# Weight folds of a Swin block and a channel attention block as rows of shifts in four column tiles, instead of one matmul for each bias column

## The chip, the cores and the metric

One Trainium2 chip, eight cores. Each core runs the same program on one image of the batch of eight; the weights are repeated for every core, and the cores do not exchange anything. The metric is the device time of one execution in microseconds, that of the slowest core.

## The reference

The input is a batch of 8 images of 192 channels and 32x32 pixels in float32. Two residual blocks follow each other:

```python
x = x + _L0_conv_ref(_gn(x), ...)   # Swin block: shifted windows of 8x8, 8 heads, then an MLP 192 -> 768 -> 192 with gelu
x = x + _L1_conv_ref(_gn(x), ...)   # channel attention: 1x1 convolution to q, k, v, depthwise 3x3, attention over channels,
                                    # pooled values (1, 3, 5, 7), depthwise 3x3/5x5/7x7 of v, 1x1 projection
```

`_gn` is a group norm with 32 groups. Inside, each block begins with a layer norm over channels and a matrix product:

```python
win = layernorm(win, ln1_g, ln1_b)                 # (win - m) * rsqrt(v + EPS) * g + b
qkv = win @ qkv_w + qkv_b
h = layernorm(xh, ln2_g, ln2_b)
h = gelu(h @ mlp_w1 + mlp_b1) @ mlp_w2 + mlp_b2
xn = (x - mu) / sqrt(var + 1e-05) * ln_w + ln_b    # second block
qkv = einsum("bchw,oc->bohw", xn, w_qkv)
```

The shift of a layer norm can be folded through the matrix behind it: `(n * g + b) @ W + c = n @ (diag(g) W) + (b @ W + c)`. The vectors `b @ W` for qkv, W1 and the second block's qkv ("wl") are what this case calls the folds. They are computed on the chip in every run.

## The kernel before

Each engine has its own instruction stream, written by hand, with semaphores between them. For the first block (layer 0) the work is cut into steps, and three tables, `PE_STEPS`, `ACT_STEPS` and `DVE_STEPS`, give the order of the steps on TensorE (PE), ScalarE (ACT) and VectorE (DVE). A step is named by its kind and the half of the image: ("in", h) turns the normalised image into tokens on PE and takes token statistics on DVE, while ACT normalises the tokens (`nrm`); ("bk", h) turns them back into channels, ACT takes the upper part of each value (`up0`, `both1`) and DVE the rest (`low0`); ("k", h, j) and ("q", h, j) project; S, PT, O, OT and xh are scores, transposed probabilities, attention output, its transpose and the output projection; bk2, hid and out are the MLP. Weights are split in the same way into an upper and a lower part ("upper" on ACT, "lower" on DVE), so that float32 products are made of fast ones.

The eight PSUM banks are handed out in turn by the class `Banks` in the order of `PE_STEPS` (line 344), with ("gn", 1), the group sums of the second block, behind the last step. `claim` makes PE wait until the use before in the same bank has been taken; `wait_full` and `wait_taken` are the waits of the other side. The tokens of the second block, ("in2", hf, j), begin again at bank 0 (line 345), whatever came before.

`KEEP_CLOCK` (line 85) gives for some uses a number of dummy matmuls, identity by identity in the bank of the use, which PE does right after the claim and ahead of the use's own waits (`claim`, line 633). In the trace they read and write first_constants only: 2 ahead of the group sums of layer 0, 4 ahead of ("in", 0), 9 ahead of ("bk", 0), 10 ahead of the group sums of layer 1 and 10 behind them, ahead of ("in2", 0, 0).

The folds of before (`fold`, line 596) have the weights as stationary side and one column as moving side: for each 128 outputs two matmuls of one column, for channels 0 to 127 (`vec`) and for the other 64 (`shifts`, the "tail shifts", zero below partition 64). There are five such steps: qk (8 matmuls, behind the group sums), v (4) and w1 0 (6) between the transposes back of both halves, w1 1 (6) behind the attention output, wl (10) behind the last MLP step. The step ("fold", "proj") carries the bias of V through the projection and stays. DVE adds the given biases and keeps the results in `bias` and `vbias`.

The DMA queue (line 453) loads in order: the image, first_constants, wqkv, w1, late constants and the last projection rows, wl, and three small tables.

`group_sums` (line 641) waits for the statistics of DVE, `group_scales` on DVE and POOL makes scales, and ACT (line 1129) and DVE (line 1455) normalise the image. ACT's stream begins with the upper weights of wq, wk and wv (line 1124), which wait for wqkv.

Of the kernel before, what the change touches and what calls it, by code (L numbers as in the profile page):

```python
# [84 lines left out]
KEEP_CLOCK = {("gn", 0): 2, ("in", 0, 0): 4, ("bk", 0, 0): 9, ("gn", 1): 10, ("in2", 0, 0): 10,  # L85
# [14 lines left out]
def rolled_pieces(hf):  # L100
# [8 lines left out]
PE_STEPS = [("fold", "qk"), ("in", 0), ("in", 1), ("bk", 0), ("fold", "v"), ("fold", "w1", 0), ("bk", 1), ("k", 0, 0),  # L109
# [8 lines left out]
            ("out", 1, 0), ("fold", "wl")]  # L118
# [7 lines left out]
DVE_STEPS = [("fold", "qk"), ("lower", "wq"), ("lower", "wk"), ("in", 0), ("in", 1), ("bk", 0), ("fold", "w1", 0),  # L126
# [4 lines left out]
             ("hid", 0, 2), ("hid", 0, 3), ("hid", 0, 4), ("hid", 0, 5), ("bk2", 1), ("out", 0, 0), ("hid", 1, 0),  # L131
             ("hid", 1, 1), ("hid", 1, 2), ("hid", 1, 3), ("hid", 1, 4), ("hid", 1, 5), ("out", 0, 1), ("out", 1, 1),
             ("out", 1, 0), ("fold", "wl")]
# [74 lines left out]
def swin_and_channel_attention(nc, x, first_in, wqkv_in_d, w1_in_d, wl_in_d, late_in, wp1_in, pool_in, up_in, chmask_in, y):  # L208
    ctx = ExitStack()
    with ctx:  # L210
# [43 lines left out]
        table_probe = sb("table_probe", [128, 2])  # L254
        nb = sb("nb", [128, 2, BLK])
# [25 lines left out]
        pts = sb("probabilities_t", [128, 2, RG, HT], F32, l0a)  # L281
        wqkv_in = sb("wqkv_in", [128, 2, WQKV], F32, l0a)
# [79 lines left out]
        s_bias = sem("biases_folded")  # L362
# [90 lines left out]
        def _(sy):  # L453
# [138 lines left out]
        def _(pe):  # L592
# [3 lines left out]
            def fold(step):  # L596

                bank, what = ps.claim(pe, step), step[1]
                e1, e2, el = ((vec[:, v:v + 1], shifts[:, n:n + 1]) for n, v in enumerate((V_E1, V_E2, V_EL)))

                def column(parts, col, w, cols, e):
                    mm(bank[parts, col:col + 1], w[:, 0, cols], e[0], stop=False)
                    return mm(bank[parts, col:col + 1], w[:, 1, cols], e[1], start=False)

                whole = slice(0, 128)
                if what == "qk":
                    pe.wait_ge(s_shifts, 2)
                    pe.wait_ge(c_wqkv, 16)
                    for j in range(2):
                        cols = slice(128 * j, 128 * j + 128)  # L610
                        column(whole, j, wq_in, cols, e1)
                        last = column(whole, 2 + j, wk_in, cols, e1)
                if what == "v":
                    column(whole, 0, wv_in, slice(0, C0), e1)
                    last = column(slice(0, C1), 1, wv_in, slice(C0, C), e1)
                if what == "w1":
                    pe.wait_ge(c_w1, 16)
                    for m in range(3 * step[2], 3 * step[2] + 3):
                        last = column(whole, m, w1_in, slice(128 * m, 128 * m + 128), e2)
                if what == "wl":  # L620
                    pe.wait_ge(c_wl, 16)
                    for t in PROJ:
                        last = column(whole, t, wl_in, slice(128 * t, 128 * t + 128), el)
                if what == "proj":

                    pe.wait_ge(s_vbias, 1)
                    ps.wait_taken(pe, ("fold", "v"))
                    pe.wait_ge(c_late, 16 * N_LATE)
                    mm(bank[C1:C1 + 1, 0:C], vbias[:, 0:1], wp0, stop=False)
# [1119 lines left out]
```

## Time and profile before

| | us |
|---|---|
| median of 3 runs | 191.87 |
| lowest and highest run | 191.38, 193.82 |
| profiled execution | 193.32 |
| spans of its eight cores | 188.2 to 190.2 |
| mean granted TensorE clock of the cores | 0.968 to 0.987 |

The profile is that one execution. A span runs from the first to the last instruction of a core; between the span of the slowest core and the execution's own time lie 3.12 us. Starts are counted from the start of a core's span.
### The profile page before, as it was taken

Reading aid. Unit: us, or ns where it says so; the run is one execution under the profiler, and the core shown is the slowest. Engines: PE = TensorE matmul, PEld = TensorE weight load, DVE = VectorE, ACT = ScalarE, POOL = GpSimd, SP = SyncE. Lnnn points to the kernel's source line nnn. Section 1 sums busy time; section 2 is a strip of 40 time slices with the busy share of each in tenths; the row PEclk is TensorE's granted clock in tenths of the full one; section 3 lists DMA queues with packets and bytes.
Section 4 is the critical chain, followed back from the end, with each engine's and each line's share of the span. In section 5 each row is a group of like instructions: output and inputs, shape, how many; then the busy total and the mean of one; then the engine's idle time right before and its main releaser. Section 6 shows DMA issues by size and latency. Waiting matters only on the chain.

```text
span 189.9 us, 3842 instructions; the slowest of 8 cores (188.2 to 190.2 us)
## 1 busy us (share of the span) xinstructions
PE 172.0 (91%) x1454; PEld 126.2 (66%) x1454; DVE 139.1 (73%) x327; ACT 101.9 (54%) x212; POOL 78.3 (41%) x144
## 2 busy tenths in 40 slices
PE   0199899999999999999999789999999998999991
PEld 0198797789789988887898578874367333664220
DVE  0537956399988899697854838999999699939123
ACT  0086464527974968151003463679996977785000
POOL 8010599940803030006102700007997989970000
PEclk9999966999999999999999999999999999999998
DMA  4999100000000000000000000020219400000005
GB/s 135 287 319 306 45 5 0 5 0 3 3 0 3 0 3 0 0 2 0 0 3 0 0 0 0 3 66 3 59 40 203 98 3 2 0 0 0 0 0 166
DMA packets 2627, 8.38 MB, mean 44 GB/s; under 512 B 393, under 2 KB 542, under 8 KB 2610
## 3 DMA queue, kind: packets, MB, share of 16 engines
q1 hardware_dynamic: 2610, 8.15, 15.6%
q8 instruction: 11, 0.18, 0.4%
q14 instruction: 6, 0.05, 0.1%
HBM read 5.17 MB, written 0.79 MB: 31 GB/s over the span
## 4 chain that ended last, share of the span: by engine, by line
PE 78%; ACT 7%; DVE 7%; DMA 3%; issue 1%; POOL 1%; DVEq 0%; ACTq 0%
PE bank L594 70%; DMA X<-in_x 3%; PE bank L671 2%; PE bank L737 2%; DVE gst_n L1279 1%; DVE bst L1314 1%; PE bank L880 1%; ACT v_tokens L1018 1%; ACT nrm L1015 1%; PE bank L657 1%; DVE nc_tail L1341 1%; ACT hp L1207 1%; DVE image L1504 1%; DVE nc_lower L1341 1%; ACT q_tail L1018 1%
## 5 line engine op out<-in xcount | busy, mean ns | idle before, releaser
L594 PE MATMUL bank<-first_constants 128*128 128x128 f32 x108 | 15.3, 297 | 8.6 <-DMA first_constants<-in_first 8.6
L594 PEld LDWEIGHTS bank<-first_constants 128*128 128x128 f32 x108 | 13.9, 207 | 8.7 <-DMA first_constants<-in_first 8.6
L524 POOL TENSOR_TENSOR rs<-ve,neg_half 128x2 f32<-128x2 f32 x12 | 8.5, 705 | 25.5 <-DVE ve L1308 25.1
L575 POOL TENSOR_TENSOR image<-image,h 128x512 f32<-128x512 f32 x8 | 10.0, 1270 | 21.2 <-ACT h L1175 21.2
L1526 DVE SCALAR_TENSOR_TENSOR bank<-vt_padded,first_constants,bank 128x512 f32<-128x512 f32 x19 | 12.8, 744 | 0.0
L1097 ACT ACTIVATE hid<-bank,bias 128x512 f32<-128x512 f32 x12 | 8.1, 684 | 8.3 <-PE bank L594 8.1
L1504 DVE SCALAR_TENSOR_TENSOR image<-raw,first_constants,image 128x512 f32<-128x512 f32 x16 | 10.9, 745 | 0.1
L1015 ACT ACTIVATE h<-X,gnb,grs 128x512 f32<-128x512 f32 x2 | 1.5, 806 | 15.9 <-POOL gnb L517 15.9
L575 POOL TENSOR_TENSOR image<-image,hp 128x512 f32<-128x512 f32 x8 | 10.0, 1272 | 0.0
L585 POOL TENSOR_TENSOR hp_tail<-hp_tail,h 128x512 f32<-128x512 f32 x7 | 9.1, 1299 | 0.7
L594 PE MATMUL bank<-both,w1s 128*128 128x512 f32 x24 | 9.3, 390 | 0.0
L1504 DVE SCALAR_TENSOR_TENSOR bank<-raw,first_constants,bank 128x512 f32<-128x512 f32 x14 | 9.3, 751 | 0.0
L515 POOL TENSOR_TENSOR grs<-gve,neg_half 128x2 f32<-128x2 f32 x2 | 1.4, 707 | 18.0 <-DVE gve L1299 18.0
L1421 DVE TENSOR_TENSOR hid_lower<-hid,hid_upper 128x512 fp32r<-128x512 f32 x12 | 8.3, 693 | 0.4
L585 POOL TENSOR_TENSOR hp_tail<-hp_tail,hp 128x512 f32<-128x512 f32 x6 | 7.9, 1317 | 0.9 <-ACT hp L1207 0.2
L594 PE MATMUL bank<-raw_v,diag_v 64*64 64x512 f32 x36 | 7.9, 588 | 0.0
L594 PE MATMUL bank<-raw_v_swapped,diag_v 64*64 64x512 f32 x36 | 7.9, 588 | 0.0
L1385 DVE TENSOR_REDUCE mx<-bank 128x8 f32<-128x512 f32 x8 | 5.5, 685 | 3.3 <-PE bank L594 3.3
L594 PE MATMUL bank<-nc_tail,wls 128*128 128x512 f32 x20 | 7.8, 391 | 0.0
L594 PE MATMUL bank<-up,w1s 128*128 128x512 f32 x24 | 7.5, 395 | 0.0
L1279 DVE BATCH_NORM_STATS2 gst_n<-X 128x6 f32<-128x512 f32 (+1 forms) x4 | 2.5, 676 | 6.7 <-DMA X<-in_x 6.7
L594 PE MATMUL bank<-nc_upper,wls 128*128 128x512 f32 x20 | 6.4, 402 | 0.9 <-DVE nc_tail L1341 0.9
(278 smaller groups left out, 532.8 us busy)
## 6 DMA issues: line engine op xcount, KB each, us to landing
late_constants<-in_late SPq DMA_DIRECT2D x1, 996.0 KB
w_in<-in_w SPq DMA_DIRECT2D x1, 768.0 KB, 10.2
wqkv_in<-in_wqkv SPq DMA_DIRECT2D x1, 704.0 KB, 7.8
wl_in<-in_wl SPq DMA_DIRECT2D x1, 640.0 KB, 14.1
v_edges<-v_padded SPq DMA_DIRECT2D x2, 315.0 KB, 5.3
v_edges<-v_padded SPq DMA_DIRECT2D x2, 288.0 KB, 3.7
X<-in_x SPq DMA_DIRECT2D x1, 512.0 KB, 5.9
out_y<-X SPq DMA_DIRECT2D x2, 256.0 KB, 2.1
```

What stands on the lines that cost most here:

```text
L524: chain.done(gp.tensor_tensor(rs[:, h, own], ve[:, h, own], neg_half[:, own], ALU.pow))
L575: gp.tensor_tensor(dst, dst, image(products[n % RING]), ALU.add).then_inc(taps_kq, 1)
L585: gp.tensor_tensor(acc, acc, products[n % RING], ALU.add).then_inc(products_added, 1)
L594: return pe.matmul(dst, lhsT, rhs, start=start, stop=stop, skip_group_check=True)
L671: last = pe.transpose(both[kt][0:n, 128 * blk:128 * blk + 128], src[:, hf, blk, cols], ident)
L737: last = pe.transpose(bank[:, cols], sp[:, h, r, cols], ident)
L1097: act.activation(hid[:, n % GELU_RING, :], ps.wait_full(act, step)[:, :], ACT.Gelu, bias=bias[:, 4 + m:5 + m]).then_inc(ps.freed(step), 1)
L1279: chain.done(dve.bn_stats(gst_n[0:n, k, j, :], src[:, HT * j:HT * j + HT]))
L1385: chain.done(dve.tensor_reduce(mx[:, h, r, :], bank, AX_X, ALU.max))
L1421: dve.tensor_tensor(hidl[:, h, m, :], own, hidu[:, h, m, :].bitcast(F32), ALU.subtract).then_inc(hidl_ready, 1)
L1504: op = dve.scalar_tensor_tensor(dst, pix, vec[:, col:col + 1], acc, ALU.mult, ALU.add)
L1526: op = dve.scalar_tensor_tensor(dst, pix, w, acc, ALU.mult, ALU.add)
```

## The change

The folds are turned round. ACT first makes `shift_rows`, 32 equal columns of shifts for each of the three layer norms and both groups of channels. With these as stationary side (128x32) and the weights as moving side, one step ("folds", 0) computes all fold rows: three tiles of 32 columns take 512 columns of wqkv, w1 and wl, and a fourth takes what is left of w1 (256), wl (128) and V (128), all in one bank, at partitions 0, 32, 64 and 96. It waits for wqkv, w1 and wl. DVE copies the bank to `folded`. The step ("biases", 0) spreads four pieces of 128 columns into bias columns: `folded` is the stationary side, four columns of the identity the moving one; the last 64 outputs of V are folded as before. DVE adds the given biases in nine small steps. The five old fold steps are gone.

With it, the load of wl moves ahead of the late constants, the dummies ahead of ("bk", 0) go from 9 to 1, and since there are three PSUM uses fewer, the bank of each later use of layer 0 changes.

```diff
-KEEP_CLOCK = {("gn", 0): 2, ("in", 0, 0): 4, ("bk", 0, 0): 9, ("gn", 1): 10, ("in2", 0, 0): 10,
+KEEP_CLOCK = {("gn", 0): 2, ("in", 0, 0): 4, ("bk", 0, 0): 1, ("gn", 1): 10, ("in2", 0, 0): 10,
...
-PE_STEPS = [("fold", "qk"), ("in", 0), ("in", 1), ("bk", 0), ("fold", "v"), ("fold", "w1", 0), ("bk", 1), ("k", 0, 0),
+PE_STEPS = [("in", 0), ("in", 1), ("folds", 0), ("bk", 0), ("bk", 1), ("biases", 0), ("k", 0, 0),
...
+            sy.dma_start(wl_in[:, :, :], wl_in_d).then_inc(c_wl, 16)
             sy.dma_start(late[:, :], late_in).then_inc(c_late, 16)
             sy.dma_start(wp1[:, :], wp1_in).then_inc(c_late, 16)
-            sy.dma_start(wl_in[:, :, :], wl_in_d).then_inc(c_wl, 16)
...
+            def fold_rows(step):
+
+                bank = ps.claim(pe, step)
+                pe.wait_ge(s_rows, 2)
+                pe.wait_ge(c_wqkv, 16)
+                pe.wait_ge(c_w1, 16)
+                pe.wait_ge(c_wl, 16)
+                for kt in range(2):
+                    for j, (n, w) in enumerate(((0, wqkv_in), (1, w1_in), (2, wl_in))):
+                        mm(bank[32 * j:32 * j + 32, :], shift_rows[:, n, kt, :], w[:, kt, 0:512], start=(kt == 0), stop=(kt == 1))
+                    mm(bank[96:128, 0:256], shift_rows[:, 1, kt, :], w1_in[:, kt, 512:768], start=(kt == 0), stop=(kt == 1))
+                for at, n, src in ((256, 2, wl_in[:, :, 512:640]), (384, 0, wv_in[:, :, 0:C0])):
+                    for kt in range(2):
+                        last = mm(bank[96:128, at:at + 128], shift_rows[:, n, kt, :], src[:, kt, :], start=(kt == 0), stop=(kt == 1))
+                last.then_inc(ps.filled(step), 1)
+
+            def spread_biases(step):
+
+                bank = ps.claim(pe, step)
+                ps.wait_taken(pe, ("folds", 0))
+                for c in range(4):
+                    mm(bank[:, 4 * c:4 * c + 4], folded[:, 128 * c:128 * c + 128], ident[:, 0:128:32])
+                mm(bank[0:C1, 16:17], wv_in[:, 0, C0:C], vec[:, V_E1:V_E1 + 1], stop=False)
+                mm(bank[0:C1, 16:17], wv_in[:, 1, C0:C], shifts[:, 0:1], start=False).then_inc(ps.filled(step), 1)
...
             act.wait_ge(c_first, 16)
+            copy(shift_rows[:, :, 0, :], vec[:, V_E1:V_EL + 1:V_E2 - V_E1].unsqueeze(2).broadcast_to([128, 3, 32])).then_inc(s_rows, 1)
+            act.wait_ge(s_shifts, 2)
+            copy(shift_rows[:, :, 1, :], shifts[:, :].unsqueeze(2).broadcast_to([128, 3, 32])).then_inc(s_rows, 1)
             for what in ("wq", "wk", "wv"):
                 upper_weights(what)
...
+                if kind == "folds":
+                    dve.tensor_copy(folded[:, :], ps.wait_full(dve, step)[:, :]).then_inc(ps.freed(step), 1)
+                if kind == "biases":
+                    biases(step)
```

On PE, from the group sums of layer 0 to the transposes back of the first half, there stand before:

```order
4 L594 MATMUL bank<-gst,first_constants 128x2 x3
5 L594 MATMUL bank<-first_constants,wqkv_in 128x1 [waits wqkv_loaded,tail_shifts_ready,zeros_set]
...
12 L594 MATMUL bank<-tail_shifts,wqkv_in 128x1
13 L594 MATMUL bank<-first_constants 128x128 x4
14 L657 MATMUL bank<-first_constants,g 128x128 [waits g1_ready,g0_ready]
...
19 L660 MATMUL bank<-first_constants,g 128x64 x4
20 L594 MATMUL bank<-first_constants 128x128 x9
21 L671 MATMUL bank<-first_constants,nrm 128x128 [waits bank2_free]
```

and in the changed kernel:

```order
4 L596 MATMUL bank<-gst,first_constants 128x2 x3
5 L596 MATMUL bank<-first_constants 128x128 [waits zeros_set]
6 L596 MATMUL bank<-first_constants 128x128 x3
7 L658 MATMUL bank<-first_constants,g 128x128 [waits g1_ready,g0_ready]
...
12 L661 MATMUL bank<-first_constants,g 128x64 x4
13 L596 MATMUL bank<-wqkv_in,shift_rows 32x512 [waits w1_loaded,wl_loaded,wqkv_loaded,shift_rows_ready]
14 L596 MATMUL bank<-w_in,shift_rows 32x512
...
22 L596 MATMUL bank<-wqkv_in,shift_rows 32x128 x2
23 L596 MATMUL bank<-first_constants 128x128
24 L672 MATMUL bank<-first_constants,nrm 128x128 [waits bank1_free]
```

The eight column folds ahead of the first transposes are gone, and twelve matmuls on row folds stand where eight of nine dummies were, behind a wait for three loads.

On PE, at the turn from layer 0 to layer 1 (gst are the group statistics, h0 and h1 the normalised image of layer 1), there stand before, with the banks' numbers:

```order
428 L594 MATMUL bank2<-tail_shifts,wl_in 128x1
429 L594 MATMUL bank3<-first_constants 128x128 [waits bank3_free]
430 L594 MATMUL bank3<-first_constants 128x128 x9
431 L594 MATMUL bank3<-gst,first_constants 128x2 [waits group_sums_ready]
432 L594 MATMUL bank3<-gst,first_constants 128x2 x3
433 L594 MATMUL bank0<-first_constants 128x128 [waits bank0_free]
434 L594 MATMUL bank0<-first_constants 128x128 x9
435 L657 MATMUL bank0<-first_constants,h0 128x128 [waits h1_ready,h0_ready,bank1_free]
```

and in the changed kernel:

```order
409 L596 MATMUL bank7<-hid_lower,w2_upper 128x512 x6
410 L596 MATMUL bank0<-first_constants 128x128 [waits bank0_free]
411 L596 MATMUL bank0<-first_constants 128x128 x9
412 L596 MATMUL bank0<-gst,first_constants 128x2 [waits group_sums_ready]
413 L596 MATMUL bank0<-gst,first_constants 128x2 x3
414 L596 MATMUL bank0<-first_constants 128x128 [waits bank0_free]
415 L596 MATMUL bank0<-first_constants 128x128 x9
416 L658 MATMUL bank0<-first_constants,h0 128x128 [waits h1_ready,h0_ready,bank1_free]
```

The ten folds of wl (the last of them is the first row of before) are gone, and the sums now stand in bank 0, the bank that the second ten dummies claim.

## Rows read from the trace of the kernel before

**Rows 1.** Spans of the cores, with mean granted clock.
```profile
core 3: 190.2 us, clock 0.987
core 7: 190.1 us, clock 0.968
```
**Rows 2.** Timeline of PE, core 3: start us, us, engine, line, operation, count, [idle before].
```profile
9.66 1.87 PE L594 MATMUL bank<-gst,first_constants 128*128 128x2 f32 x8
11.39 0.57 PE L594 MATMUL bank<-first_constants,wqkv_in 128*128 128x1 f32 x2
...
14.81 2.05 PE L594 MATMUL bank<-first_constants 128*128 128x128 f32 x8
16.66 1.06 PE L657 MATMUL bank<-first_constants,g 128*128 128x128 f32 x4
...
19.92 4.10 PE L594 MATMUL bank<-first_constants 128*128 128x128 f32 x18
23.86 1.04 PE L671 MATMUL bank<-first_constants,nrm 128*128 128x128 f32 x8
24.73 0.28 PE L594 MATMUL bank<-first_constants,wqkv_in 128*128 128x1 f32 x2
...
26.85 1.81 PE L671 MATMUL bank<-first_constants,nrm 128*128 128x128 f32 x8
28.31 1.20 PE L594 MATMUL bank<-up,wk 128*128 128x512 f32 x2
```
**Rows 3.** Timelines of ACT, POOL and DVE, core 3, first 30 us.
```profile
10.52 1.28 ACT L1034 ACT_TABLE_LOAD   x1 [10.52 <-DMA wqkv_in<-in_wqkv]
...
14.11 2.62 ACT L1015 ACTIVATE g<-X,gnb,grs 128x448 f32<-128x448 f32 x6
...
21.06 1.72 ACT L1015 ACTIVATE nrm<-bank,nb,rs 128x192 f32<-128x192 f32 x4 [3.40 <-DVE gtok L1320]
...
25.78 1.71 ACT L1015 ACTIVATE nrm<-bank,nb,rs 128x192 f32<-128x192 f32 x4
...
13.27 0.20 POOL L517 TENSOR_TENSOR gnb<-gnm,grs 128x2 f32<-128x2 f32 x1
...
18.16 0.63 DVE L1314 BATCH_NORM_STATS2 bst<-bank 128x6 f32<-128x192 f32 x2 [1.06 <-PE bank L660]
```
**Rows 4.** Windows of core 3: busy time of each engine, then PEclk, DMA share, GB/s.
```profile
28.00:29.00 1.00, 1.00 (x6) 0.83 (x4) 0.04 (x1) 0.73 (x3) 1.00 (x5) 0.50 0.00 0
```
**Rows 5.** Matmuls in tiles: timeline of core 3, and group of the page.
```profile
151.00 7.15 PE L594 MATMUL bank<-v_edges,diag_edges 128*64 128x512 f32 x32
...
L594 PE MATMUL bank<-raw_v,diag_v 64*64 64x512 f32 x36 | 7.9, 588 | 0.0
L594 PE MATMUL bank<-raw_v_swapped,diag_v 64*64 64x512 f32 x36 | 7.9, 588 | 0.0
```
**Rows 6.** DMA, core 3: the issue of wl, and us from issue to landing (last number).
```profile
4.47 0.81 SPq L461 DMA_DIRECT2D wl_in<-in_wl  x1
...
wl_in<-in_wl SPq DMA_DIRECT2D x1, 640.0 KB, 14.8
```
**Rows 7.** Timelines of DVE and PE, core 3, around the third W1 fold.
```profile
61.53 0.62 DVE L1398 TENSOR_TENSOR on<-bank,rden 128x192 f32<-128x192 f32 x2
...
62.01 0.31 PE L757 MATMUL bank<-first_constants,on 128*128 128x128 f32 x1
```
**Rows 8.** Timelines of PE and DVE, core 3, at the turn to layer 1.
```profile
94.59 0.28 PE L594 MATMUL bank<-first_constants,wl_in 128*128 128x1 f32 x2
...
96.74 2.48 PE L594 MATMUL bank<-first_constants 128*128 128x128 f32 x20
99.06 0.95 PE L594 MATMUL bank<-gst,first_constants 128*128 128x2 f32 x8
...
102.79 0.63 PE L657 MATMUL bank<-first_constants,h 128*128 128x128 f32 x4 [0.45 <-ACT h L1015]
...
97.54 0.16 DVE L1286 TENSOR_TENSOR gst<-gst,gsq 128x2 f32<-128x2 f32 x1
...
100.43 0.16 DVE L1297 TENSOR_TENSOR gve<-bank,gsq 128x2 f32<-128x2 f32 x1
```
**Rows 9.** Timeline of PE, core 7, at the same turn.
```profile
99.26 4.21 PE L594 MATMUL bank<-first_constants 128*128 128x128 f32 x20
103.31 0.60 PE L657 MATMUL bank<-first_constants,h 128*128 128x128 f32 x4
```

More of the change, by code:

```diff
@@ L117 @@
             ("hid", 1, 1), ("hid", 1, 2), ("hid", 1, 3), ("hid", 1, 4), ("hid", 1, 5), ("out", 0, 1), ("out", 1, 1),
-            ("out", 1, 0), ("fold", "wl")]
+            ("out", 1, 0)]
 ACT_STEPS = [("in", 0), ("bk", 0), ("in", 1), ("bk", 1), ("upper", "w1"), ("qk", 0), ("upper", "wl"), ("S", 0, 3),
@@ L281, in swin_and_channel_attention @@
         pts = sb("probabilities_t", [128, 2, RG, HT], F32, l0a)
+        folded = sb("folded_rows", [128, 512], F32, l0a)
         wqkv_in = sb("wqkv_in", [128, 2, WQKV], F32, l0a)
@@ L598, in fold @@
                 bank, what = ps.claim(pe, step), step[1]
[L599 to L623, printed above, removed]
                 if what == "proj":
-                    pe.wait_ge(s_vbias, 1)
-                    ps.wait_taken(pe, ("fold", "v"))
+                    ps.wait_taken(pe, ("biases", 0))
                     pe.wait_ge(c_late, 16 * N_LATE)
@@ L687, in l0 @@
                     fold(step)
+                if kind == "folds":
+                    fold_rows(step)
+                if kind == "biases":
+                    spread_biases(step)
                 if kind == "in":
@@ L1090, in l0 @@
                     if (h, m) == (0, 0):
-                        for i in range(2):
-                            ps.wait_taken(act, ("fold", "w1", i))
                         act.wait_ge(s_split, split_at("w1"))
@@ L1146, in _ @@
                 if hf == 1:
-                    ps.wait_taken(act, ("fold", "wl"))
                     for due in PROJ_EARLY:
@@ L1345, in fold @@
                 bank, what = ps.wait_full(dve, step), step[1]
-                if what == "v":
-                    dve.tensor_tensor(vbias[:, 0:1], bank[:, 0:1], vec[:, V_VB:V_VB + 1], ALU.add).then_inc(s_vbias, 1)
-                    dve.tensor_tensor(vbias[0:C1, 1:2], bank[0:C1, 1:2], vec[0:C1, V_VB + 1:V_VB + 2], ALU.add).then_inc(ps.freed(step), 1)
-                if what == "qk":
-                    chain.done(dve.tensor_tensor(bias[:, 0:2], bank[:, 0:2], vec[:, V_QB:V_QB + 2], ALU.add))
-                    dve.tensor_tensor(bias[:, 2:4], bank[:, 2:4], vec[:, V_KB:V_KB + 2], ALU.add).then_inc(ps.freed(step), 1)
-                    chain.wait()
-                    dve.tensor_scalar(bias[:, 0:2], bias[:, 0:2], HD ** -0.5, None, ALU.mult).then_inc(s_bias, 1)
-                if what == "w1":
-                    m = 3 * step[2]
-                    dve.tensor_tensor(bias[:, 4 + m:7 + m], bank[:, m:m + 3], vec[:, V_B1 + m:V_B1 + m + 3], ALU.add).then_inc(ps.freed(step), 1)
-                if what == "wl":
-                    dve.tensor_copy(bias[:, 10:15], bank[:, 0:5]).then_inc(ps.freed(step), 1)
                 if what == "proj":
@@ L1361, in fold, with biases @@
                     dve.tensor_tensor(wp1[C1:C1 + 1, :], bank[C1:C1 + 1, 0:C], wp1[C1:C1 + 1, :], ALU.add).then_inc(ps.freed(step), 1)
+            def biases(step):
+                bank = ps.wait_full(dve, step)
+                rows = bank[:, 0:16].rearrange("p (c j) -> p j c", j=4)
+                chain.done(dve.tensor_tensor(bias[:, 0:2], rows[:, 0, 0:2], vec[:, V_QB:V_QB + 2], ALU.add))
+                dve.tensor_tensor(bias[:, 2:4], rows[:, 0, 2:4], vec[:, V_KB:V_KB + 2], ALU.add)
+                dve.tensor_tensor(bias[:, 4:8], rows[:, 1, :], vec[:, V_B1:V_B1 + 4], ALU.add)
+                dve.tensor_tensor(bias[:, 8:10], rows[:, 3, 0:2], vec[:, V_B1 + 4:V_B1 + 6], ALU.add)
+                dve.tensor_copy(bias[:, 10:14], rows[:, 2, :])
+                dve.tensor_copy(bias[:, 14:15], rows[:, 3, 2:3])
+                dve.tensor_tensor(vbias[:, 0:1], rows[:, 3, 3:4], vec[:, V_VB:V_VB + 1], ALU.add)
+                dve.tensor_tensor(vbias[0:C1, 1:2], bank[0:C1, 16:17], vec[0:C1, V_VB + 1:V_VB + 2], ALU.add)
+                chain.wait()
+                dve.tensor_scalar(bias[:, 0:2], bias[:, 0:2], HD ** -0.5, None, ALU.mult).then_inc(ps.freed(step), 1)
             def l0(step):
@@ L1366, in l0 @@
                     fold(step)
+                if kind == "folds":
+                    dve.tensor_copy(folded[:, :], ps.wait_full(dve, step)[:, :]).then_inc(ps.freed(step), 1)
+                if kind == "biases":
+                    biases(step)
                 if kind == "lower":
```

12 lines of the change are left out of this document (6 added, 6 removed), and 6 rows, old and new, of tables (DVE_STEPS, PE_STEPS).

## The prediction

> **What bounds the kernel now.** I read the cores' spans first. The eight cores lie within 2 us and the slowest, core 3, spans 190.2 us [rows 1]; all that follows is read on core 3 unless another core is named. The profiled execution took 193.32 us, so 3.12 us lie outside its span; the median of the three runs is 191.87 us, 1.45 us below the profiled one. I work out a difference on the span, set it against 193.32 and carry the same difference to the median.
>
> Then the timeline of PE with what released each stretch. PE is hardly ever idle, but not always useful: rows that read and write only first_constants are the dummies of KEEP_CLOCK. Three places count.
>
> First, the front. PE does the group sums at 9.66, the eight column folds of Q and K until 14.81, four dummies, and only at 16.66 the first transposes, which then take until 19.92 for both halves. Nine dummies follow until 23.86, the transposes back, the folds of V and half of W1 until 26.85, transposes again, and the first K projection at 28.31 [rows 2]. Beside it stand ACT, POOL and DVE [rows 3]: the scales are ready at 13.47 (13.27 + 0.20), ACT starts the normalised image only at 14.11, because it came from a table load that stood behind the arrival of wqkv, and DVE starts the token statistics at 18.16 after 1.06 us of idle time.
>
> The clock is the second thing. Nine dummies take 4.10 us at 19.92, ten take 2.48 us at 96.74 [rows 2, 8]: the first stand at 1.2 GHz, although the clock column does not say so that early. It reads 0.50 again from 28 to 29 us, when K is projected [rows 4]; ahead of that PE did transposes and folds.
>
> Third, the turn to the next layer. Its statistics are ready on DVE at 97.70 (97.54 + 0.16), but PE does the group sums at 99.06, when the folds of wl and ten dummies are through. From there the chain runs PE, DVE, POOL, ACT and the transposes start at 102.79; the ten dummies behind the sums lie beside it [rows 8].
>
> **The front.** ACT's table load (1.28 us) now stands behind first_constants instead of wqkv, and two copies of 96 columns follow. ACT would come to the image at 14.11 - 1.28 = 12.83, before the scales; so it starts at 13.5, 0.6 us sooner. The first half needs two of its six pieces, about 1.1 of the 2.62 us: 14.6. PE is there already, since its eight folds (14.81 - 11.39 = 3.42 us, 0.43 each at 1.2 GHz) are gone. Transposes of both halves: 14.6 to 17.9. DVE was free at 17.1 and loses three small bias steps, 0.2 us: statistics start at 16.9, 1.2 us sooner, and ACT's normalised tokens end at 21.06 + 1.72 - 1.2 = 21.6.
>
> Now the row folds, at 17.9. Each of three column tiles has two matmuls of 512 columns, the fourth the same number in six pieces. A matmul in f32 is two instructions. No row of before has four tiles of 128x32. The nearest: 128x64 in two tiles, 32 instructions in 7.15 us, is 0.45 us for each pair side by side; 64x64 in four tiles, 72 instructions in about 7.9 us, is 0.44 us for each four [rows 5]. So four tiles side by side cost 4 x 0.44 = 1.8 us at 2.4 GHz, 2.2 us if the fourth tile's last four matmuls stand behind the others, and 3.5 to 4.4 us at 1.2 GHz. One after another, six matmuls of 512 columns, two of 256 and four of 128 make 2 x (3 x 0.87 + 0.44) + 4 x 0.22 = 7.0 us at 2.4 GHz and 14 at 1.2. I take 3.2 us, mostly at the lower level: end at 21.1. With the dummies cut from nine to one, the transposes back wait for ACT and end at 22.0, where they ended at 24.73.
>
> The Trainium skill ("TensorE: Matmul & The Clock Gate", Part 3) reports three column tiles of 512 columns at 2.38 times one, not three times. By that rule the folds would take about 2.2 us at 2.4 GHz; the trace disagrees for two tiles of full height, which run at 1.9 of 2, and the sum is the same since ACT ends later.
>
> wl must have landed by 17.9. Before, it was issued at 4.47 and landed 14.8 us later, at 19.3, behind 996 KB that now come after it [rows 6]. I take it as landed; at worst the folds start 1.4 us later, of which 0.5 us are covered by ACT. The DVE copy of the folded rows (0.7 us) stands between statistics and the lower parts, where DVE waits anyway.
>
> From the end of those transposes to the first K projection it was 28.31 - 24.73 = 3.58 us, a chain through ACT (copies and 1.71 us of normalising [rows 3]) that hid the ten folds between them. That cover stays, but the new step is not under it: four selections and two short columns come behind the second transposes, 2.2 us at 0.43 each at 1.2 GHz, 1.2 us at 0.21 (24.73 to 26.85 for ten folds). K starts at 22.0 + 3.6 + 2.2 = 27.8 against 28.31. If the clock holds it is 26.8, and the projections at half speed go as well, worth another 1.2 us: -2.7. The other bound is +1.2: K starts sooner, but the low level lasts one more stretch. I take **-0.3**, next to the row, since what stands ahead of K (transposes, short matmuls, a wait) is of the kind that stood there when the clock was at 0.50. Of the 5.7 us that PE is spared ahead of the transposes back, nearly all is given back by that chain and by the clock.
>
> **The middle.** Three folds of W1 (1.36 us) go from between the last attention products and the transposes at 62.01. They hid DVE's division, which ends at 62.15 [rows 7]. The first transposes can go 0.7 us sooner, the second pair cannot; **-0.3**, bounds -0.5 and 0. The DVE steps of the folds, 0.15 us each, were in idle time.
>
> **The turn.** Without the folds of wl (2.15 us) the dummies end at 96.7 + 2.3 - 2.15 = 96.9, and the statistics are what is late: DVE, without its fold step, is done at 97.4. Sums at 97.45 instead of 99.06: -1.6. But the banks move: the dummies behind the sums now claim bank 0, the one that holds the sums, and wait until DVE has taken them, 100.59 - 99.06 = 1.53 us after their start. The dummies then end 1.53 + 2.4 = 3.9 us after it, where the transposes started after 3.73: +0.2. Queued behind them are all transposes of the layer. So **-1.4** if the clock holds.
>
> PE now has one gap of some 0.6 us ahead of the sums and one behind them, and the dummies stand further apart. Core 7 shows the price: its clock fell between folds and dummies there, ten dummies took 4.21 us and its transposes started at 103.31, although the core had been ahead of core 3 [rows 9]. Bounds: 0, and 1.8 us for ten dummies at 0.21 instead of 0.12 for each instruction plus 0.5 for slow transposes, 2.3. The slowest of eight cores counts, so I take **+1.3** of it.
>
> **Sum:** -0.3 - 0.3 - 1.4 + 1.3 = -0.7. Profiled 193.32 - 0.7 = 192.6; median 191.87 - 0.7 = **191.2 us**. A measurement of this kernel tells about 2% (3.8 us) from no change, so this is within it.
>
> **Rivals.** *The clock holds* at both places: front -2.7, middle -0.3, turn -1.4, less 1 us as the slowest core has not all of it: -3.4, 188.5 us. For it: the folds of one column were weak work and are gone, the row folds are dense. Against: the clock column at K, on every core.
>
> *The wait behind the group sums costs more than the folds gave* (slower). The ten dummies wait for DVE, the clock falls in the gaps on the slowest core, and they take 4.2 us: end at 99.0 + 4.2 = 103.2, slow transposes 0.5 more, against 102.79: +0.9. The middle takes off 0.3, and a front whose low clock lasts a little longer adds 0.3: +0.9, 192.8 us. It decides where those dummies take over 3.9 us. For it: core 7. Against: seven cores held through it, but with less of a gap.
>
> *The tiles run one after another:* the folds take 7.0 to 14 us from 17.9; with the clock rising on the way about 9.5, end at 27.4 instead of 21.1, hidden up to 21.6. K comes 5.8 us later than in my front, though at full clock (-1.2): +4.6 - 0.7, about 195.8 us. Against it: both rows of 5. *The change does not do what it says:* wl lands after 19.3 and the folds only replace the dummies: front 0 to +0.9, 192.1 us.
>
> **Chances.** Forecast 0.50, clock holds 0.14, slower at the turn 0.27, tiles one after another 0.05, wl late 0.04. Forecast's own range 190.3 to 192.3. The range of 8 in 10 takes in the slower rival and most of the first: 189.2 to 193.5. Faster by over 2% (below 188.0) needs the first rival and more: 0.06. Slower by over 2% (above 195.7) needs the tiles in a row: 0.05. Within: 0.89.
>
> **What would show it.** Right: image on ACT at 13.5, transposes at 14.6, row folds starting near 17.9 and ending before 21.6 with four tiles' starts close together, K near 27.8 with the clock at 0.50; sums 0.1 us behind DVE's statistics; an idle gap of 0.6 us behind them. Wrong: K before 27 at full clock (too careful), folds over 5 us (tiles), a clock of 1.00 on all cores from 96 to 103 (the +1.3 falls away), or a slowest core set by something past 103 us, which I take as moved as a whole.

## The result

| | us |
|---|---|
| before, median (lowest to highest run) | 192.19 (191.38 to 194.05) |
| changed, median (lowest to highest run) | 193.33 (192.56 to 193.97) |
| changed, profiled execution | 193.97 |

Each kernel ran 20 times. The ratio of changed to before is 1.0046, with a 95% interval of 1.0024 to 1.0069: slower by 0.9 us (the medians differ by 1.14), where 0.7 us faster was forecast. That is far below the 2% bound, but it has the other sign, and it lies nearest to the rival "the wait behind the group sums costs more than the folds gave" (192.8 us). As the next sections show, that rival had the sign right and only part of the place. Medians here are over all executions of a kernel; a few of them, in the experiments, took up to 25 us longer with the cores of one die at a lower clock, and the ratios, which are of means, leave those out.

### The profile page after: what moved, and what is told of

Its sections match the earlier page's. It is cut to its first block, busy times and chain, and to the rows that moved or that the text cites. A ratio compares the mean times of both kernels' runs of the same rounds, so it can differ in the third digit from the quotient of the medians.

```text
span 192.0 us, 3747 instructions; the slowest of 8 cores (185.3 to 192.0 us)
## 1 busy us (share of the span) xinstructions
PE 169.0 (88%) x1406; PEld 121.1 (63%) x1406; DVE 139.8 (73%) x329; ACT 102.2 (53%) x214; POOL 78.3 (41%) x144
## 4 chain that ended last, share of the span: by engine, by line
PE 73%; ACT 9%; DVE 8%; DMA 5%; issue 1%; SPq 1%; POOL 0%; DVEq 0%; ACTq 0%
PE bank L596 65%; DMA wqkv_in<-in_wqkv 5%; PE bank L672 2%; PE bank L742 2%; PE bank L658 1%; PE bank L885 1%; ACT v_tokens L1023 1%; ACT nrm L1020 1%; PE bank L661 1%; DVE nc_tail L1346 1%; ACT hp L1212 1%; DVE image L1514 1%; DVE nc_lower L1346 1%; DVE bst L1419 1%; ACT q_tail L1023 1%
## 5 line engine op out<-in xcount | busy, mean ns | idle before, releaser
L596 PEld LDWEIGHTS bank<-first_constants 128*128 128x128 f32 x92 | 14.0, 235 | 10.2 <-DMA first_constants<-in_first 9.0
L526 POOL TENSOR_TENSOR rs<-ve,neg_half 128x2 f32<-128x2 f32 x12 | 8.5, 707 | 25.8 <-DVE ve L1313 25.4
L1020 ACT ACTIVATE qT<-bank,bias 128x512 f32<-128x512 f32 x4 | 2.8, 689 | 8.7 <-PE bank L596 8.7
## 6 DMA issues: line engine op xcount, KB each, us to landing
wl_in<-in_wl SPq DMA_DIRECT2D x1, 640.0 KB, 12.9
```

The lines of the kernel that those rows point to most:

```text
L526: chain.done(gp.tensor_tensor(rs[:, h, own], ve[:, h, own], neg_half[:, own], ALU.pow))
L596: return pe.matmul(dst, lhsT, rhs, start=start, stop=stop, skip_group_check=True)
L1020: return act.activation(dst, src, ACT.Identity, bias=shift, scale=scale)
```

## The profile after

The spans come first again. Where the slowest core spanned 190.2 us [rows 1], it is now core 2 with 192.0 us, but core 1 needs only 185.3. A spread of 6.7 us between cores that do the same work is new. It is no accident of this execution: over the 20 runs, the 160 spans of single cores fall into three groups by their mean granted clock. 23 at 0.997 or 0.998 last 185.1 to 187.3 us, 53 at 0.977 to 0.979 last 187.7 to 189.1, and 84 at 0.968 to 0.970 last 189.5 to 192.0. The slowest core of every run is one of the third group.

```profile
core 1: 185.3 us, clock 0.997
core 2: 192.0 us, clock 0.970
```

The timeline of PE, core 2, up to the first K projection, with the columns of [rows 2]:

```profile
10.00 1.71 PE L596 MATMUL bank<-gst,first_constants 128*128 128x2 f32 x8
...
15.54 1.11 PE L658 MATMUL bank<-first_constants,g 128*128 128x128 f32 x4 [1.91 <-ACT g L1020]
...
18.86 1.06 PE L596 MATMUL bank<-wqkv_in,shift_rows 128*32 128x512 f32 x1
18.86 1.06 PE L596 MATMUL bank<-w_in,shift_rows 128*32 128x512 f32 x1
18.87 1.06 PE L596 MATMUL bank<-wl_in,shift_rows 128*32 128x512 f32 x1
18.88 1.06 PE L596 MATMUL bank<-w_in,shift_rows 128*32 128x256 f32 x2
...
22.43 0.80 PE L596 MATMUL bank<-first_constants 128*128 128x128 f32 x2
23.02 1.22 PE L672 MATMUL bank<-first_constants,nrm 128*128 128x128 f32 x8
26.18 1.82 PE L672 MATMUL bank<-first_constants,nrm 128*128 128x128 f32 x8 [1.94 <-ACT nrm L1020]
27.79 1.71 PE L596 MATMUL bank<-first_constants,folded_rows 128*128 128x4 f32 x8
...
29.95 1.22 PE L596 MATMUL bank<-up,wk 128*128 128x512 f32 x2
```

Four tiles' first matmuls start within 0.02 us of each other, so the tiles do run side by side, and the whole step takes 22.43 - 18.86 = 3.57 us. Ahead of it, PE waits 1.91 us for ACT. Behind it stands what the old folds and dummies used to fill: 1.94 us of idle time for the normalised tokens. Then the biases, with nothing beside them: 29.95 - 27.79 = 2.16 us on the path to K. K starts at 29.95, where it started at 28.31 [rows 2].

Beside it, the timeline of ACT, core 2, as [rows 3]. ACT now comes to the image from the upper weights of wq, wk and wv, of which those of wq waited for wqkv until 12.11:

```profile
12.11 0.91 ACT L1039 ACTIVATE wq<-wqkv_in,gammas 128x256 fp32r<-128x256 f32 x2 [2.66 <-DMA wqkv_in<-in_wqkv]
...
14.41 2.61 ACT L1020 ACTIVATE g<-X,gnb,grs 128x448 f32<-128x448 f32 x6
```

The windows of core 2, with the columns of [rows 4], show how long the low clock lasts: it is at 0.50 from 28 to 29 us, as before, and still at 0.50 from 32 to 33 us, where the kernel before was back at 1.00 on every core, and again at the turn:

```profile
28.00:29.00 1.00, 1.00 (x7) 1.00 (x6) 0.70 (x2) 1.00 (x4) 1.00 (x5) 0.50 0.00 0
...
32.00:33.00 1.00, 1.00 (x4) 0.81 (x3) 0.45 (x1) 0.00 (x0) 1.00 (x5) 0.50 0.00 0
...
102.00:103.00 1.00, 1.00 (x7) 1.00 (x6) 0.45 (x1) 0.45 (x1) 0.82 (x6) 0.50 0.00 0
```

wl is issued at 3.35 and lands 12.9 us later, at 16.2, well ahead of the folds at 18.86 (it was 19.3 [rows 6]):

```profile
3.35 0.79 SPq L461 DMA_DIRECT2D wl_in<-in_wl  x1
...
wl_in<-in_wl SPq DMA_DIRECT2D x1, 640.0 KB, 12.9
```

The timeline of PE at the turn, first core 2, then core 1:

```profile
96.70 2.40 PE L596 MATMUL bank<-first_constants 128*128 128x128 f32 x20
99.62 1.05 PE L596 MATMUL bank<-gst,first_constants 128*128 128x2 f32 x8 [0.52 <-DVE gst L1291]
101.31 4.13 PE L596 MATMUL bank<-first_constants 128*128 128x128 f32 x20 [0.64 <-DVE gve L1302]
105.24 0.63 PE L658 MATMUL bank<-first_constants,h 128*128 128x128 f32 x4
```

```profile
94.55 1.05 PE L596 MATMUL bank<-gst,first_constants 128*128 128x2 f32 x8 [0.52 <-DVE gst L1291]
96.24 2.50 PE L596 MATMUL bank<-first_constants 128*128 128x128 f32 x20 [0.64 <-DVE gve L1302]
98.58 0.60 PE L658 MATMUL bank<-first_constants,h 128*128 128x128 f32 x4
```

Both cores have the same two gaps, 0.52 us ahead of the sums and 0.64 behind. On core 1 the ten dummies behind take 2.50 us and the transposes start 4.03 us after the sums. On core 2 they take 4.13 us, and the transposes start 5.62 us after the sums. Cores 0, 3, 4, 5, 6 and 7 go as core 2 (5.27 to 5.65 us). Before, core 3 needed 3.73 us [rows 8], and core 7 alone fell [rows 9].

From the start of those transposes to the end, each core of both profiled executions takes 86.7 to 87.8 us, so what happens ahead of them sets the span. The slowest core of each, from stage to stage:

| start of, us | before, core 3 | changed, core 2 | stage's difference |
|---|---|---|---|
| group sums, layer 0 | 9.66 | 10.00 | +0.34 |
| first scores | 35.24 | 37.55 | +1.97 |
| first hidden layer of the MLP | 66.27 | 68.37 | -0.21 |
| group sums, layer 1 | 99.06 | 99.62 | -1.54 |
| transposes of layer 1 | 102.79 | 105.24 | +1.89 |
| end of span | 190.2 | 192.0 | -0.65 |

No work of the change lies behind the last row. The granted clock of core 3 before reads 0.81 from 126 to 129 us, and that of core 2 after reads 1.00 there. Cores 0 to 3 before need 87.4 to 87.8 us for this stage, cores 4 to 7 only 86.7 to 86.8. The spans in the table differ by 1.8 us, more than the kernels do: over the runs that the ratio takes in the slowest core's span is 191.35 us on average, against 190.0 for the kernel before in the runs beside the first experiments.

## The experiments

Every kernel below ran beside the kernel before on the same chip, and ratios are to it. The theory was that the front loses through the uncovered biases and the low clock at K, and the turn through the two gaps around the sums; the rivals were that the tiles, the early load of wl or the missing dummies cost the time.

### One: the bank of the sums

```diff
-        ps.add(range(8), [("gn", 0)] + [use for step in PE_STEPS for use in step_uses(step)] + [("gn", 1)])
+        ps.add(range(8), [("gn", 0)] + [use for step in PE_STEPS for use in step_uses(step)])
+        ps.add((3,), [("gn", 1)])
```

> The changed kernel, but the group sums of layer 1 stand in bank 3 as before, so that the ten dummies behind them no longer wait for DVE. Theory (that wait opens a second gap and the clock falls there on seven of eight cores): the dummies follow the sums at once, the clock reads 1.00 around 100 us on most cores, sums to transposes takes 3.7 us instead of 5.6, and the slowest core ends 1.5 to 2 us sooner than in the changed kernel, about 0.995 times the kernel before. Rival (the gap ahead of the sums alone does it): the clock still falls on most cores, sums to transposes stays over 4.5 us, and the time stays that of the changed kernel, about 1.005.

Measured: 191.68 us against 192.17, ratio 0.9958 (0.9938 to 0.9979). Timeline of PE, core 4, at the turn:

```profile
99.06 1.05 PE L597 MATMUL bank<-gst,first_constants 128*128 128x2 f32 x8 [0.52 <-DVE gst L1292]
99.98 2.48 PE L597 MATMUL bank<-first_constants 128*128 128x128 f32 x20
102.90 0.63 PE L659 MATMUL bank<-first_constants,h 128*128 128x128 f32 x4 [0.44 <-ACT h L1021]
```

With the sums in bank 3 the dummies follow them at once, take 2.48 us, and the transposes start 3.84 us after the sums, on all eight cores. The gap ahead of the sums is still there (0.52), and no core falls at the turn. The bank cost 1.65 us of 193.33, and without it the change is a small gain, 0.4% with an interval of 0.2 to 0.6.

### Two: the bank alone, in the kernel before

```diff
+        ps.add((0,), [("gn", 1)])
```

> The kernel before, but with the group sums of layer 1 in bank 0 instead of 3, so that the ten dummies behind them wait for DVE, and nothing else. Theory (two gaps near each other, ahead of the sums and behind them, let the clock fall; the kernel before has its ten folds of wl and no gap ahead): one gap of 0.6 us behind the sums costs 0.2 to 0.3 us, sums to transposes 4.0 us on most cores, the clock at 1.00 on at least five cores, about 1.002 times the kernel before. Rival (the gap behind the sums is enough by itself): sums to transposes 5 us or more on most cores and about 1.007.

Measured: 192.62 us against 192.58, ratio 1.0000 (0.9979 to 1.0020). Timeline of PE, core 3:

```profile
97.37 2.48 PE L595 MATMUL bank<-first_constants 128*128 128x128 f32 x20
99.68 0.95 PE L595 MATMUL bank<-gst,first_constants 128*128 128x2 f32 x8
101.27 2.50 PE L595 MATMUL bank<-first_constants 128*128 128x128 f32 x20 [0.64 <-DVE gve L1298]
103.61 0.60 PE L658 MATMUL bank<-first_constants,h 128*128 128x128 f32 x4
```

The same gap of 0.64 us behind the sums, but none ahead, as the folds of wl still cover DVE. The transposes start 3.93 us after the sums, and the clock reads 1.00 there on all eight cores. So the gap behind alone costs 0.2 us, as the prediction had it. In these two kernels either gap alone left every core at 1.00; in the changed kernel both stand there, one from the bank, one from the folds that went, and seven cores fell. Both gaps are not the only way to a low clock: core 7 of the kernel before fell with neither [rows 9], and experiment eight has seven such cores.

### Three: the biases under the chain

```diff
-("bk", 0), ("bk", 1), ("biases", 0), ("k", 0, 0),
+("bk", 0), ("biases", 0), ("bk", 1), ("k", 0, 0),
```

and the same in DVE's table.

> The changed kernel, but the spreading into bias columns stands between the transposes back of the two halves, as the old folds did, instead of behind the second. Theory (2.2 us of matmuls came out from under ACT's chain onto the path): from the second transposes to the first K projection 2.2 us less, K starts near 26.5 on the cores where it was 28.7 to 29.9; half of that or more reaches the end, about 1.000 times the kernel before. Rival (the start of K is not what decides, the clock is: K sooner means more K at 1.2 GHz): K starts 2 us sooner but the scores start less than 1 us sooner, 1.003 or more.

Measured: 190.79 us, ratio 0.9918 (0.9884 to 0.9952). Timeline of PE, core 2:

```profile
23.52 1.16 PE L596 MATMUL bank<-first_constants,folded_rows 128*128 128x4 f32 x8 [1.06 <-DVE folded_rows L1375]
...
25.13 1.97 PE L672 MATMUL bank<-first_constants,nrm 128*128 128x128 f32 x8
26.75 1.20 PE L596 MATMUL bank<-up,wk 128*128 128x512 f32 x2
```

The biases now stand where PE idled 1.94 us, and K starts at 26.75 instead of 29.95 on this core (25.1 to 27.05 over the eight). That is more than the 2.16 us of the step, and the gain is larger than expected (0.9918, where 1.000 was): on four of the cores the clock at K is not low at all, where it was one. The edit and the clock are not told apart here. The turn is untouched: six cores fall and need 5.26 to 5.66 us, two need 4.02.

### Four: both

> Both edits together. Theory: the gains add, 1.5 to 2 us at the turn and 1 to 2 us in the front, about 0.988 times the kernel before. Rival (what the slowest core loses to the clock in one place is lost whatever the place): less than the larger of the two alone.

Measured: 188.57 us, ratio 0.9809 (0.9781 to 0.9836). The two parts add up: 193.33 - 1.65 - 2.54 = 189.1. All cores go from sums to transposes in 3.84 us, and only three have a low clock at K.

### Five: dummies in the idle time ahead of the second transposes

```diff
-KEEP_CLOCK = {("gn", 0): 2, ("in", 0, 0): 4, ("bk", 0, 0): 1, ("gn", 1): 10,
+KEEP_CLOCK = {("gn", 0): 2, ("in", 0, 0): 4, ("bk", 0, 0): 1, ("bk", 1, 0): 6, ("gn", 1): 10,
```

> The changed kernel with six dummies ahead of the transposes back of the second half, in PE's idle time of about 1.9 us, where it waits for ACT. Theory (the clock at K falls because PE has little dense work between the row folds and K): more cores keep 1.00 at K, and those that fall, fall later; scores start 2 to 3 us sooner on these; since the turn still has its waits, about 0.995 times the kernel before. Rival (transposes and selections of this length keep no clock, whatever stands between): K at 0.50 on seven cores as now, and 1.005 or more.

Measured: 190.48 us, ratio 0.9891 (0.9864 to 0.9919). Timeline of PE, core 7:

```profile
22.42 1.50 PE L596 MATMUL bank<-first_constants 128*128 128x128 f32 x12
...
24.52 1.37 PE L672 MATMUL bank<-first_constants,nrm 128*128 128x128 f32 x8 [0.60 <-ACT nrm L1020]
...
26.93 0.73 PE L596 MATMUL bank<-up,wk 128*128 128x512 f32 x2
```

Nothing is taken away here and six dummies are added, yet it is 2.85 us faster than the changed kernel, more than expected (0.9891, where 0.995 was). Twelve instructions take 1.50 us of the idle time; the K projection's first pair shows 0.73 us instead of 1.22, and only two cores have a low clock at K. Six start their scores at 32.7 to 33.3, the other two at 33.6 and 34.1, where the changed kernel has 32.5 to 37.6. On the slowest core, 4, it takes 24.81 us from the sums to the scores; the changed kernel's slowest took 27.55 and that of before 25.58. So the front's loss is the longer low clock: without it the front is 0.8 us shorter than before, with the biases still uncovered. At the turn, with the gaps of 0.52 and 0.64 us unchanged, only four of the eight cores fell in this execution, core 4 among them; why four and not seven is open.

### Six: nine dummies, as before, ahead of the first transposes back

> The changed kernel with 9 dummies instead of 1 ahead of the transposes back of the first half. Theory (the row folds leave PE free before ACT's tokens come, and one dummy is enough for what follows, since the clock falls later in transposes and selections anyway): the transposes back start 1 to 1.5 us later and end so, K starts 1 us later and still at 0.50, about 1.009 times the kernel before. Rival (the eight missing dummies are why the clock is low for two stretches at K): K is projected at 1.00 from some point sooner than now, scores start sooner, about 1.000.

The edit sets ("bk", 0, 0) from 1 to 9. Measured: 194.43 us, ratio 1.0098 (1.0073 to 1.0122). Timeline of PE, core 2:

```profile
21.78 2.27 PE L596 MATMUL bank<-first_constants 128*128 128x128 f32 x18
23.89 1.04 PE L672 MATMUL bank<-first_constants,nrm 128*128 128x128 f32 x8
...
30.03 1.22 PE L596 MATMUL bank<-up,wk 128*128 128x512 f32 x2
```

Those dummies run at full clock (2.27 us) and the transposes come later than without them, and K is at 1.22 us a pair all the same, on all eight cores. ACT's tokens were ready before: in the changed kernel its `nrm` ends at 19.99 + 1.72 = 21.71 on core 2, and the transposes back start at 23.02. So in this place the dummies only delay work that is ready, and the eight that the change took away are not what made the clock low.

### Seven: all three, with dummies in the idle time

```diff
+KEEP_CLOCK = {..., ("biases", 0): 6, ...}
-                bank = ps.claim(pe, step)
+                bank = claim(step)
```

on top of experiment four (the second line lets `spread_biases` do the dummies).

> The version of both edits (group sums in bank 3, biases spread between the two transposes back) with six dummies ahead of the biases, in PE's idle time there. Theory (clock at K): the clock is 1.00 from 22 to 100 us on all or nearly all cores, K near 26, and the slowest core ends about 1 us sooner than with both edits alone: 0.977 times the kernel before. Rival (on cores that come late to the biases the dummies are in the way): K starts up to 1.3 us later on these, and the time is no better than 0.981.

Measured: 187.54 us, ratio 0.9751 (0.9724 to 0.9778). PE of core 5, the slowest, and its window at K:

```profile
core 5: 185.2 us, clock 0.994
```

```profile
23.23 1.50 PE L597 MATMUL bank<-first_constants 128*128 128x128 f32 x12
24.57 0.95 PE L597 MATMUL bank<-first_constants,folded_rows 128*128 128x4 f32 x8
...
25.78 1.09 PE L673 MATMUL bank<-first_constants,nrm 128*128 128x128 f32 x8
26.63 0.71 PE L597 MATMUL bank<-up,wk 128*128 128x512 f32 x2
```

```profile
28.00:29.00 1.00, 1.00 (x6) 0.81 (x5) 0.94 (x4) 1.00 (x2) 1.00 (x5) 1.00 0.00 0
```

The clock reads 1.00 at K and at the turn on all eight cores, whose spans are 183.9 to 185.2 us. This is the fastest version, 2.5% below the kernel before (2.2 to 2.8) and 5.8 us below the changed kernel, whose folds it keeps as they are: what failed was not the folds but what stands around them.

### Eight: the same dummies in the kernel before

The edit adds ("bk", 1, 0): 6 to the kernel before.

> The kernel before with six dummies ahead of the transposes back of the second half, where it has its column folds and hardly any idle time. Theory (in the changed kernel dummies help since the row folds left PE idle there; here they stand on the path): K starts about as much later as the dummies take, 0.7 to 1.3 us; what the clock gives back at K is at most as much: 1.000 to 1.006 times the kernel before. Rival (the row folds have no part in it, any kernel with dummies there holds its clock): K at 1.00 on most cores, scores 1.5 us sooner, 0.990.

Measured: 195.75 us against 192.38, ratio 1.0137 (1.0091 to 1.0184): slower than either theory had it. Timeline of PE, core 4:

```profile
27.07 2.62 PE L594 MATMUL bank<-first_constants 128*128 128x128 f32 x12
...
30.93 0.71 PE L594 MATMUL bank<-up,wk 128*128 128x512 f32 x2
```

In the kernel before, the folds of V and W1 fill that time, so the dummies push the second transposes and K back (K at 28.65 to 30.9, before 26.2 to 28.5). The clock falls in the front on all eight cores as it did, for 3.4 us on six of them and 6.8 on two, but a good part of the low stretch now lies over dummies and transposes instead of K: on cores 1, 4 and 6 K's first pair takes 0.71 us, and from K to the scores it is 5.9 to 6.4 us over the cores, before 6.4 to 7.8. So the rival had K's clock right in part, and still the scores come later, at 34.9 to 37.0 (before 33.1 to 35.6).

The front is the smaller part of the loss. At the turn the clock also fell on seven of eight cores, beginning between 97 and 100 us, where in the profile of the kernel before only one fell. On the slowest core, 3, from scores to sums it takes 64.68 us (before 63.82) and from sums to transposes 5.54 (before 3.73). Nothing there was edited, and PE has no idle gap there; why more cores fell is open.

### Nine: wl behind the other constants again

The edit moves the load of wl back behind the late constants and the last projection rows.

> The changed kernel with the load of wl behind the late constants, as before. Theory: wl lands near 19.3 instead of 16, the row folds start at 19.3 instead of 18 and end 1.3 us later, the transposes back of the first half start 0.5 to 1 us later; about 1.008 times the kernel before. Rival (the front has slack there): the time of the changed kernel, 1.005.

Measured, in four runs: 194.95 us, ratio 1.0117 (1.0077 to 1.0158). Timeline of PE, core 7:

```profile
20.42 1.03 PE L596 MATMUL bank<-wqkv_in,shift_rows 128*32 128x512 f32 x1 [2.29 <-DMA wl_in<-in_wl]
```

PE idles 2.29 us for wl; the folds start at 18.6 to 20.4 over the cores instead of 17.7 to 18.9, and K at 27.9 to 31.1. The early load is worth about 1.4 us by the two ratios (1.0117 and 1.0046).

### Ten: the folds in one tile

```diff
+                mm(bank[:, :], ident, wqkv_in[:, 0, 0:512])
...
-                        mm(bank[32 * j:32 * j + 32, :], shift_rows[:, n, kt, :], w[:, kt, 0:512], start=(kt == 0), stop=(kt == 1))
+                        mm(bank[96:128, :], shift_rows[:, n, kt, :], w[:, kt, 0:512], start=(kt == 0), stop=(kt == 1))
```

> The changed kernel with all row folds in one and the same column tile (partitions 96 to 127), so that no two can run side by side; one matmul of 512 columns ahead of them fills the rest of the bank. Three of the four fold rows are overwritten, so the biases are not those of the reference. Theory (the price of tiles in a row, which the four tiles save): the folds take 7.0 us at 2.4 GHz and 14 at 1.2, together 9 to 12 us instead of 3.4 from the first row fold to the dummy, plus 0.9 to 1.7 for the matmul that fills, and the time rises by 5 to 9 us. Rival (the starts close together in the trace are only how the records look): the folds take 3.5 to 4.4 us here too.

Measured, one run: 199.34 us against 192.38. Timeline of PE, core 1:

```profile
19.95 1.92 PE L596 MATMUL bank<-wqkv_in,shift_rows 128*32 128x512 f32 x2
21.65 1.72 PE L596 MATMUL bank<-w_in,shift_rows 128*32 128x512 f32 x2
23.21 1.02 PE L596 MATMUL bank<-wl_in,shift_rows 128*32 128x512 f32 x2
24.07 0.59 PE L596 MATMUL bank<-w_in,shift_rows 128*32 128x256 f32 x2
...
28.47 0.49 PE L596 MATMUL bank<-first_constants 128*128 128x128 f32 x2
```

The same matmuls, one behind another, take 28.47 - 19.95 = 8.5 us, a little less than the 9 to 12 expected, at both levels: 21.65 - 19.95 = 1.70 us for a matmul of 512 columns at first, 24.07 - 23.21 = 0.86 us for one later. Every core ends 3 us and more behind the slowest of the changed kernel (spans of 195.2 to 197.4). Side by side the folds took 3.57 us on core 2, at the lower level throughout. All in one tile at that level would be six matmuls of 1.70, two of half and four of a quarter of that, 13.6 us (an estimate), so the four tiles gave 3.8 times one. The rival of tiles one after another is out.

## Why the prediction was wrong

**The front** is the step that failed, at "K starts at 22.0 + 3.6 + 2.2 = 27.8" and at "I take -0.3". From sums to scores the slowest core lost 1.97 us, outside the bounds -2.7 and +1.2 too. In start times, the forecast means scores at 35.24 - 0.3 = 34.9, and they started at 37.55. Of these 2.6 us, 2.15 arose ahead of K (29.95 instead of 27.8) and 0.46 behind it. The parts:

- The image on ACT was put at 13.5, "before the scales"; it starts at 14.41. The table load no longer stands in the chain, but the six activations on wq, wk and wv do (12.11 to 14.41), and wqkv landed at 12.11 on this core, where it was 10.52 on core 3 before. The prediction let ACT's chain follow the old landing. It is not the same everywhere: on core 7, nearly as slow, ACT starts at 13.87. Transposes: 14.6 forecast, 15.54 measured; row folds: 17.9 forecast, 18.86 measured, +0.96.
- Row folds: 3.2 us forecast, 3.57 measured, four tiles at once, +0.37. Right in kind, with the whole step at the lower level. The Trainium skill ("TensorE: Matmul & The Clock Gate", Part 3) gives three column tiles of 512 columns 2.38 times one. By that table the six matmuls of the three full tiles, 6 x 1.70 = 10.2 us at 1.2 GHz by experiment ten, would take 10.2 / 2.38 = 4.3 us, an estimate; the trace does not agree, since all four tiles took 3.57 us, hardly more than the 2 x 1.70 = 3.4 us of a single tile.
- From the end of the folds to the end of the transposes back, 0.9 us forecast, 26.18 - 1.94 - 22.43 = 1.81 measured, +0.91. The transposes were to wait for ACT; they waited for PE itself, behind late folds and a dummy, and ran at the lower level.
- wl in time: right, 16.2.
- Biases uncovered, 2.2 us: 2.16 measured, and experiment three shows the price. The sum was right by luck: six matmuls at 0.43 us make 2.6. The four selections took 0.41 each and the two for the last 64 outputs of V 0.52 together. With the wait for ACT, from the transposes back to K, it was 5.71 us where 5.8 was forecast.
- The clock: the forecast kept it "next to the row", at 0.50 for as long as before, and put the worst at one more stretch of low clock against an earlier K. Here the low stretch lasted 6.8 us on four cores, core 2 among them, and 3.4 on three. Before, it was 6.8 us on two cores, neither of them the slowest. On core 2 it began before 27 us and lay over the second transposes, the biases and K. From K to the scores core 2 took 7.60 us, 0.67 more than core 3 before.

The clock is in these parts more than once. On core 1, where it came up during the folds and stayed, K starts at 26.59, as the prediction put it for that case ("if the clock holds it is 26.8"), and the scores at 32.48. Experiment five shows what the low stretch is worth: six dummies in idle time, and nothing else, give 2.85 us. Experiment seven, with the clock at 1.00 on all eight cores and the biases covered, has K at 25.4 to 26.6. So the mis-sized term is the front: it took ACT and PE to be done sooner ahead of K than they were, and the low clock to be no longer than before.

What the prediction did not ask is what PE would do around the transposes once folds and dummies were gone: 1.91 us of idle time stand ahead of the first transposes now, and 1.94 between the transposes back of the two halves. That dummies in the second of these keep the clock on six of eight cores is shown. That the folds had kept it is not so: the kernel before, with its ten folds there, had a low clock on all eight cores. Why the low stretch became the long one on four cores instead of two stays open.

One more figure does not follow from its rows, and nothing hangs on it: "the 5.7 us that PE is spared ahead of the transposes back". Eight folds (3.42 us) and eight of nine dummies (3.5) are 6.9 us, and the row folds take 3.2 of them back, which leaves 3.7.

**The middle** was -0.3 and came as -0.21; the transposes behind the division wait for DVE 0.67 us, as PE's timeline on core 2 shows:

```profile
63.70 0.33 PE L762 MATMUL bank<-first_constants,on 128*128 128x128 f32 x1 [0.67 <-DVE on L1409]
```

**The turn** came near in each of its parts. Sums sooner: 1.6 forecast, 1.54 measured. The gap behind them: 0.6 forecast, 0.64 measured. The wait on bank 0: +0.2 forecast; experiment two shows 3.93 against 3.73. The clock: +1.3 taken of 2.3; seven of eight cores fell, and from sums to transposes core 2 lost 1.89, of which 0.3 is the wait (4.03 on core 1, whose clock held) and 1.6 the clock. Sum: +0.35 measured, -0.1 forecast. The rival asked for dummies over 3.9 us and got 4.13; it put the transposes at 103.7 and the front at +0.3. So it had the right sign, and its number came near by luck: at the turn 0.35 us were lost, in the front 1.97.

**What stayed as forecast:** the end moves as a whole with the transposes of layer 1, on every core.

## What to carry to other kernels

Work that is taken out of a hand-made order also takes out its cover: ask of each removed instruction what wait it hid and what PE does in its place, and put dummies where the new idle time is, not where the old ones stood. A PSUM bank that shifts because uses were removed can put a wait behind an instruction that had none; pin the bank of a use whose neighbour may not wait. And where the low clock is one of the terms, ask how many cores it will take and how long it may last: the slowest of eight decides, and three small repairs of order, bank and idle time (experiment seven) were worth 5.8 us, where the edit as it stood lost 0.9.

## What the runs showed of the hardware

- Two short gaps around eight instructions of two columns (0.52 us ahead, 0.64 behind) went with a low clock at the turn far more often than one. In the six profiled executions with both gaps (changed kernel and experiments three, five, six, nine and ten) 40 of 48 cores fell; in the four with one gap (experiments one, two, four and seven) 0 of 32. With neither it was one of eight in the kernel before and seven of eight in experiment eight, so gaps are not the whole of it.
- Cores with the same instruction stream differed: in the changed kernel's profile the low clock at K lasted 6.8 us on four cores, 3.4 on three, and one core fell neither at K nor at the turn. It was 6.7 us ahead of the slowest.
- Transposes, selections with four moving columns, matmuls of one column and the waits for ACT went with a low clock at K on seven cores of the changed kernel; with twelve dummy instructions and the selections between the transposes (experiment seven) it was high on all eight.
- Four 128x32 tiles with 512 moving columns run side by side in float32 at close to four times one tile: 3.57 us for the whole step at 1.2 GHz, against 13.6 us in one tile at that level (an estimate from 1.70 us for one matmul of 512 columns) and 8.5 us measured in one tile, of which a part ran at the higher clock.
